# Scores over a head's own 32 rows, products of three heads side by side, and late value sums in two parts

### Which function is being tuned?

```python
x = x + _L0_attn_ref(_layernorm(x), ...)          # causal, ALiBi bias
x = x + _L0_xattn_ref(_layernorm(x), ctx, mask)   # 77 context tokens, masked
x = x + _L0_ffn_ref(_layernorm(x), ...)           # shared and routed experts
x = x + _L1_attn_ref(_layernorm(x), ...)          # softmax over all keys, then causal
x = x + _L1_xattn_ref(_layernorm(x), ctx, ...)    # slots, 3 rounds
x = x + _L1_ffn_ref(_layernorm(x), ...)           # block-quantised
# first stage
scores = q @ k.T / sqrt(8) + bias
probs = softmax(where(causal, scores, -inf)); out = probs @ v
# third attention
alpha = softmax(q @ k.T / sqrt(8)); alpha = where(causal, alpha, 0); Y = alpha @ v
```

### Which lines change?

The scores use only the 32 rows of their head, in all three stages; the masked copies are gone, and `Kf` has four buffers. A maximum product of one head and the score products of two other heads are issued next to each other (`both`); their masks, where there are any, follow behind all three. The heads of the late maxima are taken in the order 2, 3, 0, 1. In a late step, the value sums of a stage are issued in two parts, with `both` between them.

```diff
-        return [(g, [(t, 1, S, 0)]) for t in range(T) for g in range(GH)]
+        return [(g, [(t, 1, S, 0)]) for t in range(T) for g in (2, 3, 0, 1)]
...
-        Qr, Kf, Qf = sb("Qr", [P, NG, S], F16), sb("Kf", [P, 2, S], F16), sb("Qf", [P, NG, S], F16)
+        Qr, Kf, Qf = sb("Qr", [P, NG, S], F16), sb("Kf", [P, NG, S], F16), sb("Qf", [P, NG, S], F16)
...
-            def keys_alone(n):
-                kw = C if group_of(n)[0] == "cross" else S
-                pool.wait_ge(sm["kf_done"], n + 1)
-                nc.gpsimd.tensor_tensor(
-                    alone_of(n)[:, :, 0:kw], Kf[:, n % 2, 0:kw].unsqueeze(1).to_broadcast([P, GH, kw]),
-                    c16[:, K_HEAD:K_HEAD + GH].unsqueeze(2).to_broadcast([P, GH, kw]), ALU.mult)\
...
+            def max_products(n, u):
                 ph, b, i = group_of(n)
-                if j == 0 and first == 0:
-                    pe.wait_ge(sm["alone_done"], n + 1)
+                if u == 0:
+                    pe.wait_ge(sm["kf_done"], n + 1)
                     if n == GROUPS:
                         pe.wait_ge(sm["ready_pen"], 2 * B)
-                for u, (g, parts) in chunk(max_units(ph), MAX_CHUNK[ph], j)[first:last]:
-                    bank = take_bank(("max", n, u))
-                    for t0, tiles, w, c in parts:
-                        for t in range(t0, t0 + tiles):
-                            dst = bank[:, c + (t - t0) * w:c + (t - t0 + 1) * w]
-                            end = nc.tensor.matmul(dst, Qr[:, i, t * P:(t + 1) * P], alone_of(n)[:, g, 0:w],
-                                                   start=True, stop=(ph != "cross"))
-                            if ph == "alibi":
-                                end = nc.tensor.matmul(dst[:, t * P:w], ident16, c16[:, K_MASK:K_MASK + w - t * P],
-                                                       start=False, stop=True, skip_group_check=True)
-                            elif ph == "cross":
-                                end = nc.tensor.matmul(dst, ident16, pen[:, b, t, :], start=False, stop=True)
-                    end.then_inc(sm["a_ready"], 1)
+                g, parts = max_units(ph)[u]
+                bank = take_bank(("max", n, u))
+                for e, (t0, tiles, w, c) in enumerate(parts):
+                    for t in range(t0, t0 + tiles):
+                        last = nc.tensor.matmul(bank[:, c + (t - t0) * w:c + (t - t0 + 1) * w],
+                                                Qr[head(g), i, t * P:(t + 1) * P], Kf[head(g), n % NG, 0:w],
+                                                start=(e == 0 and t == t0), stop=(ph == "late"), skip_group_check=True)
+                if ph == "late":
+                    last.then_inc(sm["a_ready"], 1)
+            def max_masks(n, u):
+                ph, b, i = group_of(n)
+                bank = ring_bank[:, RING["max", n, u] % 2]
+                if ph == "alibi":
+                    for t, _, w, c in max_units(ph)[u][1]:
+                        last = nc.tensor.matmul(bank[:, c + t * P:c + w], ident16, c16[:, K_MASK:K_MASK + w - t * P],
+                                                start=False, stop=True, skip_group_check=True)
+                    last.then_inc(sm["a_ready"], 1)
+                elif ph == "cross":
+                    nc.tensor.matmul(bank[:, 0:T * C], ident16, pen[:, b].rearrange("p t c -> p (t c)"),
+                                     start=False, stop=True, skip_group_check=True).then_inc(sm["a_ready"], 1)
+            def maxima(n, j, first=0, last=None):
+                for u, _ in chunk(max_units(group_of(n)[0]), MAX_CHUNK[group_of(n)[0]], j)[first:last]:
+                    max_products(n, u)
+                    max_masks(n, u)
...
+            def score_products(n, u):
+                ph, b, i = group_of(n)
+                if u == 0:
+                    pe.wait_ge(sm["qfin_done"], n + 1)
+                use = units_before(n) + u
+                pe.wait_ge(sm["s_free"], use + 1)
+                m = C if ph == "cross" else P
+                for e, (k, q0, c) in enumerate(key_stages(ph)[u // 2]):
+                    for h in range(2):
+                        g = 2 * (u % 2) + h
+                        last = nc.tensor.matmul(pair_bank[0:m, use % 2, h, c:c + S - q0], Kf[head(g), n % NG, k * P:k * P + m],
+                                                Qf[head(g), i, q0:S], start=(e == 0), stop=(ph == "late"),
+                                                skip_group_check=True)
+                if ph == "late":
+                    last.then_inc(sm["s_ready"], 1)
+            def score_masks(n, u):
+                ph, b, i = group_of(n)
+                use = units_before(n) + u
+                if ph == "alibi":
+                    for k, q0, c in key_stages(ph)[u // 2]:
+                        for h in range(2):
+                            last = nc.tensor.matmul(pair_bank[:, use % 2, h, c:c + P], ident16, c16[:, K_MASKT:K_MASKT + P],
+                                                    start=False, stop=True, skip_group_check=True)
+                    last.then_inc(sm["s_ready"], 1)
+                elif ph == "cross":
+                    for h in range(2):
+                        last = nc.tensor.matmul(pair_bank[0:C, use % 2, h], ident16[0:C, 0:C], penT[:, b, :],
+                                                start=False, stop=True, skip_group_check=True)
+                    last.then_inc(sm["s_ready"], 1)
             def scores(n, j, first=0, last=None):
-                ph, b, i = group_of(n)
-                if j == 0 and first == 0:
-                    pe.wait_ge(sm["qfin_done"], n + 1)
-                for u, _ in chunk(range(EXP_UNITS[ph]), EXP_CHUNK[ph], j)[first:last]:
-                    use = units_before(n) + u
-                    pe.wait_ge(sm["s_free"], use + 1)
-                    pair = pair_bank[:, use % 2]
-                    m = C if ph == "cross" else P
-                    heads = [(2 * (u % 2) + h, pair[0:m, h]) for h in range(2)]
-                    for k, q0, c in key_stages(ph)[u // 2]:
-                        for g, dst in heads:
-                            end = nc.tensor.matmul(dst[:, c:c + S - q0], alone_of(n)[:, g, k * P:k * P + m],
-                                                   Qf[:, i, q0:S], start=True, stop=(ph != "cross"))
-                        for g, dst in heads:
-                            if ph == "alibi":
-                                end = nc.tensor.matmul(dst[:, c:c + P], ident16, c16[:, K_MASKT:K_MASKT + P],
-                                                       start=False, stop=True, skip_group_check=True)
-                            elif ph == "cross":
-                                end = nc.tensor.matmul(dst[:, c:c + S - q0], ident16[0:C, 0:C], penT[:, b, :],
-                                                       start=False, stop=True)
-                    end.then_inc(sm["s_ready"], 1)
+                for u, _ in chunk(range(EXP_UNITS[group_of(n)[0]]), EXP_CHUNK[group_of(n)[0]], j)[first:last]:
+                    score_products(n, u)
+                    score_masks(n, u)
+            def both(m, mj, me, n, j, e):
+                of_exp = group_of(n)[0]
+                us = []
+                if m < chain_end(n):
+                    of_max = group_of(m)[0]
+                    us = chunk(max_units(of_max), MAX_CHUNK[of_max], mj)[me:me + 1]
+                es = chunk(range(EXP_UNITS[of_exp]), EXP_CHUNK[of_exp], j)[e:e + 1]
+                for u, _ in us:
+                    max_products(m, u)
+                for v, _ in es:
+                    score_products(n, v)
+                for u, _ in us:
+                    max_masks(m, u)
+                for v, _ in es:
+                    score_masks(n, v)
...
-            def sum_values(n, s):
+            def sum_values(n, s, first=0, last=None):
                 ph, b, i = group_of(n)
                 units = EXP_UNITS[ph]
                 parts = sum_parts(ph, s)
-                if s == 0:
+                if s == 0 and first == 0:
                     pe.wait_ge(sm["sums_taken"], 1 + n)
                     pe.wait_ge(sm["v_staged"], n + 1 if ph != "late" else 2 * (n + 1) - LATE)
-                pe.wait_ge(sm["s_free"], CREDIT + units_before(n) + 2 * s + 2)
-                if ph == "late":
+                if first == 0:
+                    pe.wait_ge(sm["s_free"], CREDIT + units_before(n) + 2 * s + 2)
+                if ph == "late" and last is None:
                     pe.wait_ge(sm["diag_ready"], (n - LATE) * units + 2 * s + 2)
                 m = C if ph == "cross" else P
-                for e, (weights, k, q0, q1, c) in enumerate(parts):
+                for e, (weights, k, q0, q1, c) in list(enumerate(parts))[first:last]:
...
                 end = chain_end(n)
                 for j in range(4):
                     if j == 1 and n + 2 < end:
-                        if n + 1 < end:
```

(127 more changed lines are left out.)

### What did one profiled run look like?

The page is one execution under the profiler, slowest core; times in us unless marked ns, Lnnn a source line. Parts: engine busy times, 40 slices in busy tenths (PEclk is TensorE's granted clock), DMA queues, the critical chain, the costliest instruction groups (busy, mean ns, idle before and its releaser), DMA issues.

```text
span 984.5 us, 17746 instructions
## 1 busy us (share of the span) xinstructions
PE 844.6 (86%) x7045; PEld 430.0 (44%) x7045; DVE 684.8 (70%) x1534; ACT 549.6 (56%) x797; POOL 386.9 (39%) x411
## 2 busy tenths in 40 slices
PE   2699999999889878999988799989989897999655
PEld 1245555555555445555655333333333332333324
DVE  4777777776565557888898777777777744446597
ACT  3255555565666554545553366656657476678444
POOL 2334344442244452200010556565756540522654
PEclk9999999999999999999998799999999899999857
DMA  9000000001000000000000000000000000000001
GB/s 279 31 1 2 1 1 2 1 1 50 1 2 2 1 1 1 1 1 2 1 1 1 1 2 1 1 1 2 1 1 1 1 1 1 0 0 1 0 1 44
DMA packets 3905, 10.97 MB, mean 11 GB/s; under 512 B 1110, under 2 KB 1622, under 8 KB 3491
## 3 DMA queue, kind: packets, MB, share of 16 engines
q1 hardware_dynamic: 3824, 9.83, 3.1%
HBM read 8.78 MB, written 1.05 MB: 10 GB/s over the span
## 4 chain that ended last, share of the span: by engine, by line
PE 59%; DVE 21%; ACT 8%; issue 5%; POOL 5%; DMA 1%; SPq 0%; POOLq 0%; DVEq 0%; ACTq 0%
PE sum_bank L1585 13%; PE ring_bank L1503 10%; PE pair_bank L1362 8%; DVE Mneg L1067 7%; PE pair_bank L1536 6%; PE sum_bank L1362 4%; PE sel_bank L1362 4%; PE ring_bank L1362 4%; ACT probs L697 2%; POOL ex L491 2%; DVE stats L930 2%; ACT O L649 1%; PE ring_bank L1594 1%; POOL probs L558 1%; PE pair_bank L1766 1%
## 5 line engine op out<-in xcount | busy, mean ns | idle before, releaser
L1067 DVE TENSOR_REDUCE Mneg<-ring_bank 128x1 f16<-128x512 f32 (+3 forms) x576 | 313.0, 577 | 97.3 <-PE ring_bank L1503 59.6
L697 ACT ACTIVATE probs<-pair_bank 128x1024 f32<-128x1024 f32 (+2 forms) x256 | 240.4, 969 | 119.0 <-PE pair_bank L1536 54.1
L506 POOL TENSOR_TENSOR probs<-Kf,c 128x2048 f16<-128x2048 f16 (+1 forms) x32 | 68.8, 2151 | 179.3 <-DVE Kf L1058 118.1
L550 POOL TENSOR_TENSOR diag<-probs,seen 128x256 f32<-128x256 f32 x128 | 92.7, 729 | 95.2 <-ACT probs L697 94.2
L1503 PE MATMUL ring_bank<-stage,Qr 128*128 128x512 f16 x256 | 97.7, 402 | 28.0 <-DVE Mneg L1067 20.5
L1503 PE MATMUL ring_bank<-probs,Qr 128*128 128x77 f16 (+4 forms) x512 | 99.2, 256 | 20.3 <-DVE Mneg L1067 13.3
L1585 PE MATMUL sum_bank<-probs,Vone 128*9 128x128 f32 (+4 forms) x1024 | 90.3, 436 | 1.5 <-ACT probs L697 1.0
L483 POOL TENSOR_TENSOR rstd<-rstd,half 128x4 f32<-128x4 f32 x24 | 24.3, 1012 | 148.8 <-DVE rstd L942 148.6
L755 ACT ACTIVATE probs<-pair_bank 128x512 f32<-128x512 f32 x72 | 42.6, 594 | 62.3 <-PE pair_bank L1362 62.3
L1536 PE MATMUL pair_bank<-Qf,stage 128*128 128x512 f16 x256 | 76.6, 384 | 0.5 <-ACT probs L697 0.5
L506 POOL TENSOR_TENSOR stage<-Kf,c 128x2048 f16<-128x2048 f16 x16 | 57.6, 3600 | 45.2 <-PE sum_bank L1362 31.3
(11 more groups left out here) (279 smaller groups left out, 1704.7 us busy)
## 6 DMA issues: line engine op xcount, KB each, us to landing
stage<-w_split_dram SPq DMA_DIRECT2D x1, 2304.0 KB, 15.3
w<-w_down_dram SPq DMA_DIRECT2D x1, 1152.0 KB, 5.0
x<-x_in_dram SPq DMA_DIRECT2D x4, 256.0 KB, 3.8
out_dram<-x SPq DMA_DIRECT2D x4, 256.0 KB, 2.1
c<-k_dram SPq DMA_DIRECT2D x1, 641.0 KB, 6.2
diag<-pen_in_dram SPq DMA_DIRECT2D x1, 616.0 KB
w<-penT_in_dram SPq DMA_DIRECT2D x1, 616.0 KB
we<-w_slots_dram SPq DMA_DIRECT2D x1, 576.0 KB, 16.2
```

The source lines that it names most:

```text
L506: nc.gpsimd.tensor_tensor(alone_of(n)[:, :, 0:kw], Kf[:, n % 2, 0:kw].unsqueeze(1).to_broadcast([P, GH, kw]), c16[:, K_HEAD:K_HEAD + GH].u ...
L550: nc.gpsimd.tensor_tensor(diag[:, u], probs[:, u].rearrange("p (r c) -> p r c", r=2)[:, :, k * P:(k + 1) * P], seen[:].unsqueeze(1).to_bro ...
L697: nc.scalar.activation(probs[:parts, (i * units + u) % slots].rearrange("p (a b) -> p a b", a=2)[:, :, 0:width], pair[:, :, 0:width], ACT. ...
L1067: last_part = nc.vector.tensor_reduce(Mneg[:, i % 2, t:t + tiles, 32 * g + M_ROW], bank[:, c:c + tiles * w].rearrange("p (t k) -> p t k", ...
```

### How long did it take before?

| | before |
|---|---|
| median of 3 runs | 989.88 us (987.9 to 990.19) |
| the profiled execution, its span | 986.61 us, 984.5 us |
| TensorE matmul busy | 844.6 us, 86% |
| VectorE busy | 684.8 us, 70% |
| ScalarE busy | 549.6 us, 56% |
| GpSimd busy | 386.9 us, 39%, of it 126.4 us in 48 masked key copies (L506) |
| mean granted TensorE clock | 0.958 |
| chain that ended last | PE 59%, DVE 21%, ACT 8%, issue 5%, POOL 5% |

### What was expected?

The prediction took TensorE to bound the two self-attention stages. From 990 us it took 40 us for the late steps, added 6 us for the first stage and took 4 us for the copies: 952 us, taken as 955 us, range 915 to 1010 us.

### Faster or slower?

Change in run time: +4.7%.

The changed kernel takes 1035.53 us (1028.63 to 1038.78, 4 runs) against 988.89 us (985.84 to 990.19, 4 runs) for the kernel before: a ratio of 1.0467, 95% interval 1.0407 to 1.0527. It is slower by about 47 us. Times in this text are medians of all runs of a kernel, and a ratio leaves out runs that are over 1.5% above the quickest one of their kernel. The profiled execution has a span of 1037.0 us, 52.5 us more than before.

A forecast was written before the change was run, and what follows sets the result against it.

The forecast's parts named there:

- the forecast's sum: Whole kernel: 990 - 40 + 6 - 4 = 952 us, taken as 955 us.
- The middle stage comes out even: Cross stage, the second attention: the change was to neither gain nor lose time there.
- The first stage: 6 us more: First attention: each step saves 2 us of columns but pays 2.4 us for 24 shape changes; 6 us more in 16 steps.
- The price of a shape change: TensorE, switching the array's shape between products: estimated at 0.1 us for each change.
- The late step: Last attention: 3.5 us less streaming, 1 us more for about ten shape changes; 2.5 us gained per step, 40 us in sixteen.
- VectorE has the room: Last attention: VectorE, busy 177.7 of 270 us, was to leave room for the late steps' gain of 40 us.
- The "20 us" for a step: Last attention: one of its 16 steps takes about 20 us, from 106 of 128 exponentials taking 260 us.
- About 4 us come back: Chain starts: GpSimd's masked key copies, 3.6 us each and mostly hidden, vanish; about 4 us gained.
- The strongest way to the other side: Each shape change costs 0.25 us: first-stage steps 4 us longer, late steps nearly even, about 1040 us; slower overall had 0.29.

### Why was the prediction wrong?

The forecast was 955 us, by 35 us of gain; measured were 1035.53 us, 47 us of loss. The main cause is the clock that was granted to TensorE (1.00 is full speed): in the cross stage, the second attention, changed to products over the 32 rows of one head, it fell from 0.98 to 0.67 and the stage grew from 109.3 to 150.3 us, with 174 products fewer. With 64 additional products of 512 columns over all 128 rows in this stage, and the rest of the change kept, the clock there was 1.00, the stage 120.6 us and the kernel 1010.9 us: more work, less time. With the cross stage put back alone, the kernel took 996.1 us. Against the forecast's sum, 38 us of gain, the profiled execution's loss of 52.5 us is 90 us off: 41 us of that in the cross stage, 30 us in the last attention, 12 us in the first, 8 us at the start.

- *"The middle stage comes out even"*, that is, the cross stage neither gains nor loses. This is the step that failed most. In products and shape changes it was nearly right: at full clock the changed stage would take 107 to 113 us, by an estimate from the run with additional products, against 109.3 us before. But the sum took the clock as given, by rows that showed 1.00 in the first and 0.97 in the last attention, and it is not: with the changed products it fell, and with full-height products added to them it came back.
- *The first stage: 6 us more.* It became 17.6 us. The price of a shape change, estimated at 0.1 us, was right, and so was the sum: fourteen of its fifteen steps were seen at full clock in one profile or another and cost 5.1 us more together. The rest goes with the clock, 0.93 instead of 1.00: seven of the steps ran below full speed, and took 1.3 to 3.0 us longer each than the same kind of step at full speed (15.2 instead of 13.70 us, for one), 11.8 us together. Across five profiles with this stage changed, it took 200.9 us at a clock of 0.97 and 206.9 us at 0.93. No run brought the clock back in this stage alone.
- *The late step (a step of the last attention) gains 2.5 us, sixteen steps 40 us; VectorE has the room.* The term was mis-sized: one kind of late step at full clock fell from 15.16 to 14.09 us, others by 0.5 to 1.1 us, and the stage by 10.3 us; with the last attention alone changed the kernel gained 13.6 us (977.7 against 991.2 us). Of the 1.4 us that the best step lacks, 0.9 us are in TensorE's busy time, which fell by 1.56 us and not by 2.5 us, so mostly the saving itself was put too high; by which of its two parts, streaming or shape changes, no run shows. The other 0.5 us are waiting: VectorE's mean share hid that it reduces in turn with TensorE over two banks, and the products' waits for it rose from 4.0 us in 70 us to 6.7 us in 72 us. The "20 us" for a step was too long as well: the steps average 16.0 us, and the window that it was read from went to 860 us, where the stage ends at 814.6 us.
- *About 4 us come back at the starts of the two chains of steps, where no key copies are awaited any more.* They didn't: the first step ended 3.6 us later, not earlier (with the first attention as before but the last one changed, 0.6 us earlier), and the stretch with the experts and the start of the last attention took 216.8 us against 216.3 us. Over the five profiles with the first attention changed alike, the first step ended between 59.2 and 64.4 us, against 60.5 us before, so nothing can be read from it either way; what moved it was not tried.
- *The strongest way to the other side: 0.25 us for each change of shape, 1040 us.* The time was close, by accident: a shape change costs 0.1 us, and the loss lies elsewhere.

The Trainium skill, "TensorE: Matmul & The Clock Gate", Part 1, says that the array's clock is gated by how busy the engine has been lately. The runs agree in direction: the clock fell where products over 128 rows gave way to products over 32 rows side by side, and came back to 1.00 when 64 products over 128 rows were added; 64 over 32 rows left it at 0.75. The Trainium skill, "TensorE: Matmul & The Clock Gate", Part 3, gives a measured speedup of 3.07 for four 32-row products side by side; the start times of three (160.76 and 160.77 us) agree with the overlap, but in the cross stage the clock took more than it gave. Read together, these two parts would have made a rival to the forecast.

What stays open is whether 32 rows fail to keep the clock because fewer rows work, or because streaming gets shorter. With two additional products over 32 rows ahead of each pair of score products the cross stage stayed at 0.75, although TensorE was as busy in its first 50 us as with two over 128 rows (46.6 and 46.8 us), which leans to the rows. With five it was at 0.67 in the one profile taken, but the runs with five scattered between 1024 and 1075 us. Open is also what the earlier stages do to a later one: the cross stage put back product for product ran at 0.93 behind the changed first attention, and at 1.00 behind the first attention of before. The last attention's other two changes, the order of its heads and the value sums in two parts, were not tried apart.

### What carries over to other kernels?

Before packing small products side by side, look for what keeps TensorE's clock at full speed in that stage: work that looks redundant, such as zero rows in a full-height product, may be what does. Then measure it stage by stage: packed alike, the last attention kept a clock of 0.95 and gained 1.3% of the kernel's time alone (0.6 to 2.0%), and the cross stage fell to 0.67 and lost 41 us. Which property of a stage decides was not tried. And count a shorter product as a gain only up to the bank that it next waits for.

### What did the runs show of the hardware?

Adding 13.7 us of products whose results nobody needs shortened the cross stage by 30 us (150.3 to 120.6 us), because the clock went from 0.67 to 1.00. The clock with 32-row products is also unsteady from run to run of one program: mean granted clocks of 0.880 to 0.891 with the whole change, 0.901 to 0.916 with two additional 32-row products, 0.866 to 0.936 with five. And going from a 128-row mask to a 32-row product or back costs about 0.1 us (0.16 us between starts, where the mask's columns need 0.06 us), the same as going from a 128-row mask to the value sums over nine columns in the kernel before (0.15 us).
